# Two graph layers and a tensor product on one core: gathers in blocks of four tiles, and the radial network moved to the degree stage

## The chip, the cores and the metric

One core of one Trainium2 chip runs the whole program. The metric is the device time of one execution in microseconds (us), as the median of several runs.

## What is computed

A graph of 6,250 nodes (512 features each) and 100,000 edges whose target ids `dst` are sorted. Two graph convolution layers with layer norms come first, then a tensor product over the edges whose weights come from a small network (the radial network) of 8 numbers per edge.

```python
# graph part, twice (layer 0 and layer 1)
h   = layer_norm(h)
agg = segment_sum(dinv[src] * dinv[dst] * h[src], dst) + self term     # per target node
h   = relu(agg @ W + b + h @ lw.T + lb)
# radial network, per edge: 8 -> 64 -> 64 -> 64
e = edge_attr_8
for W in (W_mlp1, W_mlp2, W_mlp3):
    e = silu(e @ W)
# tensor product: weights e @ W_mlp4 times the sender's features, summed per target, then projected
```

## The kernel before, in words

Nodes are cut into 49 windows of 128, edges into 784 tiles of 128 (`NT`). Since `dst` is sorted, a window's edges are a range of consecutive tiles; before, ranges are kept in pairs of tiles (392 pairs). A pair on the border of two windows belongs to both. From the ids that the reference draws, the 49 ranges hold 440 pairs together, so 48 pairs are taken twice.

The stages, in the order of the profile:

1. **Degree stage** (about 48 to 207 us). VectorE writes one-hot tiles of the ids (lines 809 and 811), TensorE counts with them (line 1060), 16 tiles per turn, 49 turns.
2. **Norm stage** (to about 465 us). It writes a table of 6,272 rows of 2 KB to HBM.
3. **Layer 0** (to about 2025 us) and **layer 1** (to about 3586 us). POOL gathers the table's rows of the edges' senders, one indirect DMA of 128 rows (256 KB) per tile (line 499), with a copy of the next two index columns per pair (line 509). VectorE writes a one-hot of the targets per pair (line 888). TensorE multiplies the one-hot with the gathered rows, 4 matmuls of 512 columns per pair (line 1094), into one PSUM bank per window. The gathered rows lie in a ring of 8 pairs (`NB = 8`); POOL signals a pair as arrived when it has issued the first gather of the pair that is 3 later (`LAG = 3`). After a window's sum come, one to six windows behind, its transposes (line 1107), the dense product of 8 f32 matmuls (line 1115) and, in layer 1, a projection (line 1130) and more.
4. **Tensor product** (to the end).

The radial network runs inside layer 0: each of the 49 windows also takes one turn of it. A turn loads 2 x 512 edges (line 377, SP queue), runs three f32 matmul layers of 2 matmuls each (lines 1157, 1164, 1176), three Silu passes on ScalarE (lines 645, 652, 658), and stores the result (line 382, SP queue). The steps of a turn are spread over windows by the function `peeled`, which is given pairs of a lag and a step: in iteration w, step f with lag d works on turn w - d. Each engine has its own such list, is in order within it, and waits on semaphores. In layer 0 the SP queue's list is:

```python
peeled(sp, [(0, load_ef), (0, self_rows), (4, store_hid), (3, store_r), (3, store_tab)])
```

`load_ef(j)` waits until the matmul of layer 1 of turn j - 1 has read the same buffer (`m1`); `store_hid(j)` waits for the third Silu of turn j (`a3`). There is one buffer `ef` for each half of a turn.

Of the kernel before, what the change touches and what calls it, by code (L numbers as in the profile page):

```python
# [28 lines left out]
LAG = 3  # L29
# [17 lines left out]
def build(nc, a, out):  # L47
    with ExitStack() as ctx:
# [23 lines left out]
        src_i = sb("src_i", [P, NT + 2], I32)  # L72
# [4 lines left out]
        iota_w = sb("iota_w", [P, P])  # L77
        zeros = sb("zeros", [P, D], BF16)
# [4 lines left out]
        rng = sb("rng", [1, 2 * NW], I32)  # L83
# [18 lines left out]
        ring_h = ring[:, :].bitcast(F16).rearrange("p (b k n) -> p b k n", b=NB, k=2)  # L102
# [8 lines left out]
        extb = sb("extb", [NW, 2, NG])  # L111
        asc = sb("asc", [NW, NG])
        asc_i = sb("asc_i", [NW, NG], I32)
        rtmp = sb("rtmp", [NW, NG])
        rtmp2 = sb("rtmp2", [NW, NG])
# [22 lines left out]
        ohp_k = ohp[:, :, :, :].rearrange("p b k n -> p (b k) n")  # L138
        ring_k = ring[:, :].bitcast(F16).rearrange("p (b n) -> p b n", n=D)
        idx = sb("idx", [P, NB, 2], I32)  # L140
        tw = sb("tw", [P, 2 * D], F16)
# [12 lines left out]
        uo = sb("uo", [P, D])  # L154

# [11 lines left out]
        def s(name):  # L167
            return sem(name)
# [4 lines left out]
                                                  s("ranges_stored"), s("ranges_loaded"))  # L173
        s_cst, s_wz, s_wsc, s_rcol = s("constants_ready"), s("weights_zeroed"), s("weights_scaled"), s("ranges_ready")
# [60 lines left out]

        def pick(eng, sel, lo, hi, body):
# [21 lines left out]
        def gcn_sems(L):  # L258
# [8 lines left out]
            S["got"] = [s(f"gcn{L}_gathered{k}") for k in range(NB)]  # L267
# [14 lines left out]
        def _(sp):  # L282
# [19 lines left out]

            sp.wait_ge(s_gext, 1)
# [8 lines left out]
            sp.dma_start(rng[:, :], rng_d.rearrange("(o w) k -> o (w k)", o=1)).then_inc(s_rld, 16)  # L312
# [26 lines left out]
            for L in range(2):  # L339
# [33 lines left out]
                def load_ef(j):  # L373
                    for b in range(2):
                        if not isinstance(j, int) or j > 0:
                            sp.wait_ge(m1, j * 2 - 1 + b)
                        sp.dma_start(ef[:, b, :], a["ef_t"][:, bass.ds((j * 2 + b) * D, D)]).then_inc(ef_in[b], 16)

                def store_hid(j):
                    for b in range(2):  # L380
                        sp.wait_ge(a3, j * 2 + 1 + b)
                        sp.dma_start(hid_d[bass.ds((j * 2 + b) * 4, 4), :, :].rearrange("g p e -> p g e"),
                                     hC[:, b, :].rearrange("p (g e) -> p g e", g=4)).then_inc(hid_out[b], 16)
# [44 lines left out]
        def _(g_):  # L428
# [44 lines left out]
            def gathers_ahead(S, table, name):  # L473
# [4 lines left out]
                g_.reg_mov(d, 0)  # L478

                def body(w):  # L480
                    lo, hi = window_range(g_, w)
                    n = g_.snap(c)
                    slot, first = g_.snap(n % NB), g_.snap(lo * 2)
                    if not isinstance(w, int) or w > 0:
# [3 lines left out]
                    g_.wait_ge(S["used"], n)  # L488
                    g_.tensor_copy(idx[:, bass.ds(slot, 1), :].rearrange("p b k -> p (b k)"),
                                   src_i[:, bass.ds(first, 2)]).then_inc(S["idx_ready"], 1)  # L490
                    with g_.Fori(lo, hi) as g:  # L491
                        n = g_.snap(c)
                        copied, following, ahead = g_.snap(d), g_.snap(n + 1), g_.snap(g * 2 + 2)
                        landed = g_.snap((n + (NB - 1 - LAG)) // NB * 32)

                        def gather(b):

                            def row(k):
                                g_.indirect_dma_start(ring_h[:, b, k, :], None, table,  # L499
                                                      bass.IndirectOffsetOnAxis(idx[:, b, k:k + 1], 0)).then_inc(S["got"][b], 16)  # L500
# [10 lines left out]
                        pick(g_, g_.snap(n % NB), 0, NB, gather)  # L511
                peeled(g_, [(0, body)])
                total = g_.snap(c)
                for b in range(NB):
                    g_.wait_ge(S["got"][b], g_.snap((total + (NB - 2 - (b - 1) % NB)) // NB * 32))
# [6 lines left out]
            g_.wait_ge(s_rld, 16)  # L522
# [10 lines left out]
        def _(ac):  # L533
# [11 lines left out]

            ac.wait_ge(deg_ready, 1)
# [25 lines left out]
            ac.wait_ge(s_rld, 16)  # L572

            for L in range(2):
# [64 lines left out]

                def act1(j):  # L640
                    for b in range(2):
                        ac.wait_ge(m1, j * 2 + 1 + b)
                        if not isinstance(j, int) or j > 0:
                            ac.wait_ge(m2, j * 2 - 1 + b)
                        ac.activation(hA[:, b, :], bank[4 + b][:, :], ACT.Silu).then_inc(a1, 1)

                def act2(j):
                    for b in range(2):
                        ac.wait_ge(m2, j * 2 + 1 + b)
                        if not isinstance(j, int) or j > 0:  # L650
                            ac.wait_ge(m3, j * 2 - 1 + b)
                        ac.activation(hB[:, b, :], bank[6 + b][:, :], ACT.Silu).then_inc(a2, 1)

                def act3(j):
                    for b in range(2):
                        after(ac, hid_out[b], j, 16)
                        ac.wait_ge(m3, j * 2 + 1 + b)
                        ac.activation(hC[:, b, :], bank[4 + b][:, :], ACT.Silu).then_inc(a3, 1)
# [79 lines left out]
        def _(ve):  # L738
# [75 lines left out]
            looped(ve, degree_onehots, NT // 16)  # L814
            ve.wait_ge(deg_sum, 1)
            ve.tensor_scalar(rdeg[:, :], bank[6][:, 0:NW], 1.0, None, ALU.add).then_inc(deg_ready, 1)
# [56 lines left out]
            ve.wait_ge(s_rld, 16)  # L873

            for L in range(2):
                S = G[L]
                c = ve.alloc_register(f"dve_gcn{L}_count")
# [3 lines left out]
                def onehots(w, S=S, c=c):  # L881
                    lo, hi = window_range(ve, w)
                    ve.drain()
# [428 lines left out]
```

## Time and profile before

| what | value |
|---|---|
| time, median of 3 runs | 6053.53 us (6045.42 to 6059.21) |
| the profiled execution | 6051.76 us, of which 6049.8 us are the span of the core |
| busy in the span | PE 4824.3 us, VectorE 3123.7, POOL 3043.2, ScalarE 2430.8 |
| granted TensorE clock, mean | 0.915 |

### The profile page before, as it was taken

How to read it: one execution, taken by the hardware profiler on the slowest of the kernel's cores; microseconds unless marked ns; L12 is line 12 of the kernel's file. 1: busy time of each engine (PE TensorE's matmuls, PEld its weight loads, DVE VectorE, ACT ScalarE, POOL GpSimd, SP SyncE). 2: the span in 40 equal slices, each digit the busy share in tenths (PEclk: the TensorE clock that was granted, in tenths of full speed). 3: DMA queues.
4: the chain of work that ended last, by engine and by line, in shares of the span. 5: the costliest groups of instructions: out<-in, count | busy, mean ns of one | idle time of the engine just before them, and what ended most of it. 6: DMA issues, size and time to landing. Idle time of an engine off the chain costs nothing.

```text
span 6049.8 us, 116733 instructions
## 1 busy us (share of the span) xinstructions
PE 4824.3 (80%) x17030; PEld 2232.7 (37%) x17031; DVE 3123.7 (52%) x8807; ACT 2430.8 (40%) x6372; POOL 3043.2 (50%) x4171
## 2 busy tenths in 40 slices
PE   2105677788999666778999989999999999999998
PEld 1001123333444212334444444444444444444444
DVE  7861123334444211233334447777777777776766
ACT  0350012334445200111222236666666666666665
POOL 0246666666666476666666624444433333333332
PEclk9996568889999756788999999999999999999999
DMA  2125566667666466666666634444434444443433
GB/s 78 59 101 159 165 179 192 195 198 212 212 210 212 139 172 173 189 194 204 211 208 210 214 119 119 116 119 117 122 114 116 116 121 116 116 115 113 117 111 101
DMA packets 420667, 915.72 MB, mean 151 GB/s; under 512 B 62887, under 2 KB 170663, under 8 KB 420504
## 3 DMA queue, kind: packets, MB, share of 16 engines
q0 software_dynamic: 211200, 692.23, 39.6%
q1 hardware_dynamic: 209432, 223.12, 11.4%
q14 instruction: 25, 0.20, 0.0%
q8 instruction: 10, 0.16, 0.0%
HBM read 812.38 MB, written 102.72 MB: 151 GB/s over the span
## 4 chain that ended last, share of the span: by engine, by line
PE 33%; issue 26%; DVE 11%; ACT 7%; DVEq 6%; POOLq 6%; POOL 5%; ACTq 5%; DMA 0%; SPq 0%; another core or an unknown queue 0%
PE bank L1115 9%; PE bank L1094 6%; PE bank L1212 4%; POOL ring L499 3%; DVEq L978 3%; ACT dense_w L699 3%; PE bank L1130 2%; ACT hB L688 2%; ACTq L685 2%; DVE hA L986 2%; DVEq L988 2%; DVE hA L972 2%; PE bank L1107 2%; POOLq L491 2%; PE bank L1176 1%
## 5 line engine op out<-in xcount | busy, mean ns | idle before, releaser
L499 POOL DMA_INDIRECT ring<-tab_d,idx x1760 | 1749.4, 994 | 735.0 <-issue 715.0
L1094 PE MATMUL bank<-ring,ohp 128*128 x3520 | 1105.3, 460 | 843.7 <-POOLq L506 647.1
L1212 PE MATMUL bank<-dense_w,oh 128*128 128x512 f32 x3520 | 1618.8, 602 | 53.4 <-DVE dense_w L995 50.5
L468 POOL DMA_INDIRECT ring<-up_d,idx x880 | 880.2, 1000 | 497.8 <-POOL idx L464 347.8
L888 DVE TENSOR_TENSOR ohp<-iota_w,dst_f 128x256 f32 x880 | 377.2, 429 | 1392.0 <-PE bank L1094 707.9
L699 ACT ACTIVATE dense_w<-hA,hC 128x128 f32<-128x128 f32 x2640 | 819.5, 389 | 656.1 <-DVE hA L986 608.4
L1094 PEld LDWEIGHTS bank<-ring,ohp 128*128 x3520 | 374.2, 106 | 1556.0 <-issue 1361.1
L1212 PEld LDWEIGHTS bank<-dense_w,oh 128*128 128x128 f32 x3520 | 632.8, 189 | 844.8 <-issue 666.9
L1115 PE MATMUL bank<-dense_w,AT 128*128 128x512 f32 x1568 | 698.0, 598 | 0.3 <-issue 0.3
L464 POOL COPY idx<-src_i 128x2 int32 x440 | 80.9, 184 | 1053.5 <-DVE dense_w L995 964.6
L1202 PE MATMUL bank<-w,hC 64*128 64x256 f32 x3520 | 515.5, 403 | 34.5 <-issue 22.7
L972 DVE SCALAR_TENSOR_TENSOR hA<-ring,hC,hB 128x128 f32<-128x128 f32 x880 | 270.5, 348 | 489.0 <-ACT hB L688 418.6
L587 ACT ACTIVATE agg<-bank,dse 128x512 f32<-128x512 f32 x98 | 67.1, 685 | 1106.9 <-PE bank L1107 404.6
L995 DVE TENSOR_TENSOR dense_w<-hA,ring 128x384 f32<-128x384 f32 x880 | 483.6, 550 | 0.0
L1202 PEld LDWEIGHTS bank<-w,hC 64*128 64x128 f32 x3520 | 325.8, 186 | 325.1 <-issue 297.6
L1115 PEld LDWEIGHTS bank<-dense_w,AT 128*128 128x128 f32 x1568 | 299.2, 194 | 357.7 <-issue 357.7
L693 ACT ACTIVATE hA<-bank,hC 128x256 f32<-128x256 f32 x880 | 360.6, 458 | 19.2 <-PE bank L1202 14.7
L688 ACT ACTIVATE hB<-ring,hC 128x128 f32<-128x128 f32 x880 | 305.3, 394 | 87.8 <-issue 79.6
L980 DVE SCALAR_TENSOR_TENSOR hB<-ring,hC,hA 128x128 f32<-128x128 f32 x880 | 270.1, 348 | 34.8
L509 POOL COPY idx<-src_i 128x2 int32 x880 | 192.2, 218 | 155.4 <-PE bank L1094 106.9
L994 DVE TENSOR_TENSOR dense_w<-hA,ring 128x128 f32<-128x128 f32 x880 | 249.1, 283 | 0.0
L1055 PE MATMUL bank<-zeros 128*128 128x512 bf16 (+1 forms) x394 | 144.5, 407 | 130.9 <-DVE hw L1018 88.3
(152 smaller groups left out, 4523.6 us busy)
## 6 DMA issues: line engine op xcount, KB each, us to landing
ring<-tab_d,idx POOLq DMA_INDIRECT x1760
hC<-hid_d SPq DMA_DIRECT2D x440, 64.0 KB
tab_d<-tout SPq DMA_DIRECT2D x98, 256.0 KB, 2.1
tw<-tab_d SPq DMA_DIRECT2D x98, 256.0 KB
hid_d<-hC SPq DMA_DIRECT2D x98, 256.0 KB
ring<-up_d,idx POOLq DMA_INDIRECT x880
r_d<-r SPq DMA_DIRECT2D x49, 256.0 KB
r0w<-r_d SPq DMA_DIRECT2D x49, 256.0 KB
```

The costliest lines, as they stand in the source:

```text
L468: g_.indirect_dma_start(ring_v[:, b, k, :], None, table, bass.IndirectOffsetOnAxis(idx_t[:, b, k:k + 1], 0)).then_inc(S["got"][b], 16)
L499: g_.indirect_dma_start(ring_h[:, b, k, :], None, table, bass.IndirectOffsetOnAxis(idx[:, b, k:k + 1], 0)).then_inc(S["got"][b], 16)
L688: ins = ac.mul(q0[:, b, k, :], ring_u[:, u, k, P:2 * P], yg[:, b, 4 * k + 1:4 * k + 2])
L693: ins = ac.mul(w13[:, k, :], w_bank[k][0][:, 0:2 * P], yg[:, b, 4 * k:4 * k + 1])
L699: ins = ac.mul(msg[:, b, k, 1, P + m * P:2 * P + m * P], t2[:, k, :], yg[:, b, 4 * k + 1 + m:4 * k + 2 + m])
L888: ve.tensor_tensor(ohp[:, bass.ds(n % NB, 1), :, :].rearrange("p b k e -> p (b k) e"), iota_w[:, :].unsqueeze(1).broadcast_to([P, 2, P]), ...
L972: ve.scalar_tensor_tensor(out=q1[:, k, :], in0=u[:, k, 2 * P:3 * P], scalar=yg[:, b, 4 * k + 2:4 * k + 3], in1=q0[:, b, k, :], op0=ALU.mul ...
L995: ins = ve.tensor_tensor(msg[:, b, k, 0, P:].rearrange("p (m u) -> p m u", m=3), w13[:, k, P:2 * P].unsqueeze(1).broadcast_to([P, 3, P]), ...
L1094: ins = pe.matmul(bank[0][:, :], ohp_k[:, bass.ds(at + k, 1), :].rearrange("p b n -> p (b n)"), ring_k[:, bass.ds((at + k) * 2 + h, 1), :] ...
L1115: ins = pe.matmul(bank[3][:, :], AT[:, i, :], (WC if i < 4 else WL)[:, i % 4, :], start=(i == 0), stop=(i == 7))
L1202: ins = pe.matmul(w_bank[k][h][:, 0:2 * P], hid[k * HID:(k + 1) * HID, b, :], w4[k * HID:(k + 1) * HID, h * 2 * P:(h + 1) * 2 * P], start= ...
L1212: ins = pe.matmul(bank[h][:, :], oh[:, b, k, :], msg[:, b, k, h, :], start=False, stop=False, skip_group_check=True)
```

## The change

The graph layers work on blocks of four tiles (196 blocks, `BT = 4`) in a ring of 4 blocks (`NK = 4`). A block on the border of two windows is gathered once: its window's first visit is the last block of the window before, with a one-hot that is shifted by 65536 (so all zero) where the two windows share no block. `LAG` is 1 block: a block counts as arrived once the third gather of the next one is issued. POOL reuses a slot when the visit that follows the slot's own is done. From the reference's ids, all 48 borders share a block, so a layer gathers 196 blocks and TensorE makes 196 + 48 = 244 visits of 8 matmuls.

The radial network leaves layer 0. Its turns run beside those of the degree histogram, on each engine in a list of its own. Some small tiles now share memory with others, the histogram's bank is another, and VectorE works out the block ranges after the histogram.

The core of the diff:

```diff
-LAG = 3
+NK = 4
+BT = 4
+LAG = 1
...
             load_x(0)
+            peeled(sp, [(0, load_ef), (2, store_hid)])
...
                 if L == 0:
-                    peeled(sp, [(0, load_ef), (0, self_rows), (4, store_hid), (3, store_r), (3, store_tab)])
+                    peeled(sp, [(0, self_rows), (3, store_r), (3, store_tab)])
...
+            peeled(ac, [(0, act1), (1, act2), (2, act3)])
             ac.wait_ge(deg_ready, 1)
...
                 if L == 0:
-                    peeled(ac, [(1, act1), (1, self_high), (2, copy_at), (3, relu_r), (3, std), (3, scaled), (3, high),
-                                (0, aggregate), (2, act2), (3, act3), (4, lambda w: None)])
+                    peeled(ac, [(1, self_high), (2, copy_at), (3, relu_r), (3, std), (3, scaled), (3, high), (0, aggregate)])
...
-            looped(pe, histogram, NT // 16)
+            peeled(pe, [(0, layer1), (0, histogram), (1, layer2), (2, layer3)])
...
                 if L == 0:
-                    peeled(pe, [(2, layer2), (0, edge_sum), (1, turn), (3, layer3), (2, dense), (0, layer1),
-                                (4, lambda w: None)])
+                    peeled(pe, [(0, edge_sum), (1, turn), (2, dense)])
...
+                            g_.wait_ge(S["used"], free[b])
+                            g_.reg_mov(free[b], visited)
                             g_.wait_ge(S["idx_ready"], copied)
                             g_.reg_add(d, d, 1)
                             row(0)
+                            row(1)
+                            g_.tensor_copy(idx_b[:, (b + 1) % NK, :], src_i[:, bass.ds(ahead, BT)]).then_inc(S["idx_ready"], 1)
+                            row(2)
                             with g_.If(n > LAG):
-                                g_.wait_ge(S["got"][(b - LAG) % NB], landed)
+                                g_.wait_ge(S["got"][(b - LAG) % NK], landed)
                                 g_.nop().then_inc(S["arrived"], 1)
-                            g_.wait_ge(S["used"], following)
+                            row(3)
                             g_.reg_add(c, c, 1)
-                            g_.tensor_copy(idx[:, (b + 1) % NB, :], src_i[:, bass.ds(ahead, 2)]).then_inc(S["idx_ready"], 1)
-                            row(1)
```

On the SP queue, in the degree stage of the changed kernel, the loop over turns reads as follows (`radial1_sum` is `m1`, the first matmul layer; `radial3_act` is `a3`, the third Silu; a row marked ISA holds the wait of the transfer that follows it):

```order
L207 ISA
L323 ISA [waits radial1_sum]
L323 DMA ef<-in_ef_t_dram 16x512
L323 ISA [waits radial1_sum]
L323 DMA ef<-in_ef_t_dram 16x512
L327 ISA
L328 ISA [waits radial3_act]
L328 DMA hid_d<-hC 128x4x128
L327 REGISTER_ALU
L328 ISA [waits radial3_act]
L328 DMA hid_d<-hC 128x4x128
L207 REGISTER_ALU
```

The two loads are those of turn j, the two stores those of turn j - 2; before, the stores in a turn of layer 0 were those of turn j - 4, with the loads of other tiles between.

On TensorE, the loop over turns of the degree stage in the changed kernel (`ef_in0` and `ef_in1` are the landings of the two loads):

```order
L1126 ISA [waits ef_in0]
L1127 MATMUL bank<-ef,w 128x512 [waits radial1_act]
L1127 MATMUL bank<-ef,w 128x512 [waits radial1_act,ef_in1]
L1111 REGISTER_ALU
L1113 MATMUL bank<-ohh,ohl 128x49 [waits degree_onehot_ready]
L1113 MATMUL bank<-ohh,ohl 128x49 x7
L1111 REGISTER_ALU
L1113 MATMUL bank<-ohh,ohl 128x49 [waits degree_onehot_ready]
L1113 MATMUL bank<-ohh,ohl 128x49 x7
```

After these rows stand the second matmul layer of turn j - 1 (line 1134) and the third of turn j - 2 (line 1141); the loop before held the two histogram groups alone.

On POOL, one slot of the gather loop in the layers, first before (one pair), then changed (one block):

```order
L502 REGISTER_ALU [waits gcn0_idx_ready]
L499 DMA ring<-tab0_d,idx 128x1024
L504 COMPARE_AND_BRANCH
L505 ISA
L504 UNCONDITIONAL_BRANCH [waits gcn0_gathered5]
L507 REGISTER_ALU
L508 ISA [waits gcn0_used]
L509 COPY idx<-src_i 128x2
L499 DMA ring<-tab0_d,idx 128x1024
```

```order
L522 ISA [waits gcn0_used]
L524 REGISTER_ALU [waits gcn0_idx_ready]
L519 DMA ring<-tab0_d,idx 128x1024 x2
L527 ISA
L527 COPY idx<-src_i 128x4
L519 DMA ring<-tab0_d,idx 128x1024
L529 COMPARE_AND_BRANCH
L530 ISA
L529 UNCONDITIONAL_BRANCH [waits gcn0_gathered3]
L519 DMA ring<-tab0_d,idx 128x1024
```

Two gathers, one copy and one wait for an earlier landing per pair became four gathers, one copy and one such wait per block; the wait for a free slot moved to the slot's head.

## Rows read from the trace of the kernel before

**Rows 1.** Windows by stage: length, busy us (count) per engine, clock, DMA share, GB/s.

```profile
40.00:210.00 170.00, 51.10 (x786) 37.67 (x786) 167.54 (x230) 0.25 (x1) 0.00 (x0) 1.00 0.01 3
465.00:2025.00 1560.00, 1250.17 (x3621) 512.86 (x3621) 507.50 (x1077) 486.49 (x734) 983.20 (x1370) 0.84 0.64 191
2025.00:3586.00 1561.00, 1241.62 (x4210) 567.95 (x4210) 489.73 (x1031) 257.12 (x446) 981.50 (x1369) 0.83 0.63 190
```

**Rows 2.** Timeline, degree stage: start us, us, engine, line, operation, idle before.

```profile
120.98 0.52 PE L1060 MATMUL bank<-ohh,ohl 128*128 128x49 bf16 x8 [1.10 <-DVE ohh L811]
...
122.59 0.51 PE L1060 MATMUL bank<-ohh,ohl 128*128 128x49 bf16 x8 [1.09 <-DVE ohh L811]
```

**Rows 3.** Chain of waits in a late window of layer 0: start us, us, what.

```profile
1608.27 1.91 PE bank L1157 x4
1610.18 1.91 PE bank L1164 x4
...
1612.31 5.18 PE bank L1094 x24
...
1618.58 1.72 PE bank L1176 x4
```

**Rows 4.** Timeline, same stretch: ScalarE's Silu passes and SP's issues.

```profile
1609.49 1.21 SPq L377 DMA_DIRECT2D ef<-in_ef_t_dram  x2
...
1616.03 1.08 SPq L382 DMA_DIRECT2D hid_d<-hC  x2
...
1623.96 1.09 ACT L652 ACTIVATE hB<-bank 128x512 f32<-128x512 f32 x2
...
1624.93 1.09 ACT L658 ACTIVATE hC<-bank 128x512 f32<-128x512 f32 x2
```

**Rows 5.** DMA issues on the page: count, KB each, median us from issue to landing.

```profile
tab_d<-tout SPq DMA_DIRECT2D x98, 256.0 KB, 2.1
...
xin<-in_x_dram SPq DMA_DIRECT2D x48, 256.0 KB, 2.8
```

**Rows 6.** Windows in layer 0, columns as in rows 1.

```profile
520.00:560.00 40.00, 24.70 (x55) 6.92 (x56) 5.53 (x13) 0.00 (x0) 29.54 (x41) 0.54 0.59 167
700.00:800.00 100.00, 66.26 (x156) 22.89 (x156) 16.63 (x37) 4.63 (x8) 69.79 (x98) 0.57 0.61 173
800.00:900.00 100.00, 72.20 (x195) 27.72 (x194) 25.61 (x56) 19.90 (x30) 65.68 (x91) 0.71 0.62 181
...
1800.00:2000.00 200.00, 189.80 (x605) 83.56 (x604) 88.23 (x180) 102.22 (x156) 105.56 (x148) 1.00 0.64 195
```

**Rows 7.** The gathers' group on the page: count | busy us, mean ns | idle before.

```profile
L499 POOL DMA_INDIRECT ring<-tab_d,idx x1760 | 1749.4, 994 | 735.0 <-issue 715.0
```

**Rows 8.** Timeline of POOL in window 0 of layer 0.

```profile
573.62 0.95 POOL L499 DMA_INDIRECT ring<-tab_d,idx  x1 [0.30 <-issue]
574.57 0.19 POOL L509 COPY idx<-src_i 128x2 int32 x1
574.91 0.97 POOL L499 DMA_INDIRECT ring<-tab_d,idx  x1 [0.15 <-issue]
578.33 0.94 POOL L499 DMA_INDIRECT ring<-tab_d,idx  x1 [2.44 <-issue]
```

**Rows 9.** Windows of line 499 alone: length, POOL busy us (gathers), clock, DMA share, GB/s.

```profile
480.00:640.00 160.00, 104.23 (x106) 0.60 0.61 173
660.00:1480.00 820.00, 482.65 (x490) 0.81 0.65 192
1480.00:1950.00 470.00, 260.67 (x260) 0.97 0.69 212
2220.00:3021.00 801.00, 483.25 (x488) 0.81 0.65 194
```

**Rows 10.** Windows, late halves of layers 0 and 1, columns as in rows 1.

```profile
1480.00:1950.00 470.00, 439.01 (x1374) 193.45 (x1373) 202.48 (x421) 223.28 (x337) 297.11 (x413) 0.97 0.69 212
...
3021.00:3485.00 464.00, 434.04 (x1645) 219.26 (x1644) 193.13 (x400) 116.32 (x204) 295.87 (x413) 0.98 0.68 211
```

More of the change, by code:

```diff
@@ L266, in gcn_sems @@
             S = {k: s(f"gcn{L}_{k}") for k in names}
-            S["got"] = [s(f"gcn{L}_gathered{k}") for k in range(NB)]
+            S["got"] = [s(f"gcn{L}_gathered{k}") for k in range(NK)]
             return S
@@ L478, in gathers_ahead @@
                 g_.reg_mov(d, 0)
+                free = [g_.alloc_register(f"pool_{name}_free{b}") for b in range(NK)]
+                for b in range(NK):
+                    g_.reg_mov(free[b], NK)
                 def body(w):
-                    lo, hi = window_range(g_, w)
+                    lo, hi = block_range(g_, w)
                     n = g_.snap(c)
-                    slot, first = g_.snap(n % NB), g_.snap(lo * 2)
+                    slot, first = g_.snap(n % NK), g_.snap(lo * BT)
                     if not isinstance(w, int) or w > 0:
@@ L544, in _, with act1, act2, act3 @@
             ac.nop().then_inc(s_wsc, 1)
+            def act1(j):
+                for b in range(2):
+                    ac.wait_ge(m1, j * 2 + 1 + b)
+                    if not isinstance(j, int) or j > 0:
+                        ac.wait_ge(m2, j * 2 - 1 + b)
+                    ac.activation(hA[:, b, :], bank[4 + b][:, :], ACT.Silu).then_inc(a1, 1)
+            def act2(j):
+                for b in range(2):
+                    ac.wait_ge(m2, j * 2 + 1 + b)
+                    if not isinstance(j, int) or j > 0:
+                        ac.wait_ge(m3, j * 2 - 1 + b)
+                    ac.activation(hB[:, b, :], bank[6 + b][:, :], ACT.Silu).then_inc(a2, 1)
+            def act3(j):
+                for b in range(2):
+                    after(ac, hid_out[b], j, 16)
+                    ac.wait_ge(m3, j * 2 + 1 + b)
+                    ac.activation(hC[:, b, :], bank[b][:, :], ACT.Silu).then_inc(a3, 1)
+            peeled(ac, [(0, act1), (1, act2), (2, act3)])
             ac.wait_ge(deg_ready, 1)
@@ L1059, in degrees @@
                 for t in range(8):
-                    ins = pe.matmul(bank[6][:, 0:NW], ohl[:, b, t, :], ohh[:, b, t, :], start=False, stop=False,
+                    ins = pe.matmul(bank[2][:, 0:NW], ohl[:, b, t, :], ohh[:, b, t, :], start=False, stop=False,
                                     skip_group_check=True)
@@ L1067, in histogram, with layer1, layer2, layer3 @@
                 degrees(j, 1)
-            touch(bank[6][:, 0:NW], NW, True)
-            looped(pe, histogram, NT // 16)
-            touch(bank[6][:, 0:NW], NW, False).then_inc(deg_sum, 1)
+            def layer1(j):
+                for b in range(2):
+                    pe.wait_ge(ef_in[b], j * 16 + 16)
+                    if not isinstance(j, int) or j > 0:
+                        pe.wait_ge(a1, j * 2 - 1 + b)
+                    pe.matmul(bank[4 + b][:, :], w1[:, :], ef[:, b, :], start=True, stop=True).then_inc(m1, 1)
+            def layer2(j):
+                for b in range(2):
+                    pe.wait_ge(a1, j * 2 + 1 + b)
+                    if not isinstance(j, int) or j > 0:
+                        pe.wait_ge(a2, j * 2 - 1 + b)
+                    pe.matmul(bank[6 + b][:, :], w2[:, :], hA[:, b, :], start=True, stop=True).then_inc(m2, 1)
+            def layer3(j):
+                for b in range(2):
+                    pe.wait_ge(a2, j * 2 + 1 + b)
+                    if not isinstance(j, int) or j > 0:
+                        pe.wait_ge(a3, j * 2 - 1 + b)
+                    pe.matmul(bank[b][:, :], w3[:, :], hB[:, b, :], start=True, stop=True).then_inc(m3, 1)
+            touch(bank[2][:, 0:NW], NW, True)
+            peeled(pe, [(0, layer1), (0, histogram), (1, layer2), (2, layer3)])
+            touch(bank[2][:, 0:NW], NW, False).then_inc(deg_sum, 1)
+            pe.wait_ge(a3, NG // 4)
             pe.wait_ge(s_big, 16 * len(W))
             pe.wait_ge(deg_ready, 1)
-            pe.wait_ge(s_rld, 16)
+            pe.wait_ge(s_blocks, 1)
             for L in range(2):
```

205 lines of the change are left out of this document (108 added, 97 removed).

## The prediction

> **What bounds the kernel now.** I read the windows by stage first. The degree stage keeps VectorE busy for 167.5 of 170 us and TensorE for 51 [rows 1]; the timeline shows TensorE waiting for each one-hot, one group of 8 small matmuls every 1.61 us (120.98 to 122.59), so 98 groups take 98 x 1.61 = 158 us [rows 2]. The two layers take 1560 and 1561 us and no engine fills them: TensorE 1250, POOL 983 [rows 1]. The windows of the gathers split them in two. Early, POOL sets the pace: in window 0 a gather comes every 160 / 106 = 1.51 us, though it takes 0.98 [rows 9]. The POOL timeline shows why: a pair needs 0.95 + 0.19 + 0.97 plus gaps of 0.15 and 0.30, so 2.6 us or 1.3 per gather, and now and then there is a hole, here 2.44 us in place of 0.30, which the profile puts to nothing but "issue" [rows 8]. The holes are worth 1.51 - 1.30 = 0.21 us per gather. Late, TensorE is busy for 439 of 470 us in layer 0 and 434 of 464 in layer 1 [rows 10]: there it sets the pace, with windows of few edges and much dense work.
>
> **The change, part by part.** The sum is made against the profiled execution, 6051.8 us, 1.8 below the median of the runs shown.
>
> *The radial network in the degree stage.* A turn on TensorE is now layer 1 of turn j, the 16 small matmuls, layer 2 of turn j - 1, layer 3 of turn j - 2: 1.91 + 0.52 + 0.51 + 1.91 + 1.72 = 6.57 us at full clock [rows 2, 3]. VectorE's 3.22 us per turn lie beside that. If nothing else held it, the stage would last 49 x 6.57 = 322 us. But the queues tie a turn to the next one. On SP, the loads of turn j + 1 stand behind the stores of turn j - 2. Those wait for the third Silu of turn j - 2, that for layer 3, which is the last work of TensorE's turn; and TensorE's next turn begins with layer 1, which waits for the load. So between the end of one turn's matmuls and the start of the next one's there lie, one after another:
>
> - three Silu passes, the second of the middle layer and two of the last; four of them take from 1623.96 to 1626.02, 0.515 each, so 1.55 us [rows 4];
> - the issue of the second store, half of the 1.08 us that two take: 0.54 us [rows 4];
> - the load itself, from issue to landing. The page gives no landing for it; the nearest rows are 2.1 us for a store and 2.8 us for a load, both of 256 KB [rows 5]. It is only 32 KB, but stands in the queue behind two stores of 256 KB; I take the middle, 2.45 us, and keep both ends.
>
> That is 4.54 us (4.2 to 4.9) in which TensorE has nothing to do, 49 times. In layer 0 the same steps had four windows of lag and TensorE had other work between; that cover is gone.
>
> The waits also cost clock. In layer 0, stretches in which TensorE alternates between bursts and waits ran at a mean granted clock of 0.54, 0.57 and 0.71, the stretch without waits at 1.00 [rows 6]. The new turn, one long burst and one long wait, is nearest to the rows at 0.57 and 0.71; I take 0.67, so that the matmuls need 6.57 / 0.67 = 9.81 us. The turn is 9.81 + 4.54 = 14.35 us, the stage 49 x 14.35 = 703 us, and the term **+545 us** (703 - 158). Its ends: 11.1 us per turn at full clock, 49 x 11.1 = 544 us, +386; 13.14 + 4.54 = 17.7 us at half clock, 866 us, +708.
>
> A page of the Trainium skill speaks against this part of the change: "TensorE: Matmul & The Clock Gate", section "HAM oscillation — how this bites in real kernels", tells of a kernel whose matmul bursts alternate with waits for transfers and which falls back to the low clock in every one of them. By that rule each turn would begin at 1.2 GHz, and the term would lie toward its upper end of +708. The rows at 0.54 and 0.57 agree with the rule, that at 0.71 only in part [rows 6].
>
> *Gathers.* From the reference's ids, a layer falls from 880 gathers (the 1760 of both layers [rows 7]) to 196 x 4 = 784: 2 more in window 0, 48 fewer in windows 1 to 24, 50 fewer in windows 25 to 48. A gather stays 256 KB and 0.98 us; the copies halve, 0.1 us per block, which I leave out. I keep the holes at 0.21 us per gather.
>
> *Layer 0.* Window 0: +2 x 1.51 = +3 us. Windows 1 to 24: 48 gathers at 820 / 490 = 1.67 us, -80 us [rows 9]. In those windows 820 - 490 x 1.51 = 80 us lie over the free cadence, partly window ends, partly slots that a TensorE busy with the radial network freed late; I take 30 of them as gone. Windows 25 to 48: they took 470 / 24 = 19.6 us each. TensorE loses 1.91 + 1.91 + 1.72 = 5.54 us of radial work per window, and the visits add matmuls: 79 visits of 8 are 632, 135 pairs of 4 were 540, and 92 at 5.18 / 24 = 0.216 us are +20 us, 0.8 per window [rows 3]; it would need 14.9 us. POOL needs 220 / 24 = 9.2 gathers x 1.51 + 3.3 us of window end (80 / 24) = 17.2 us and becomes the bound: 24 x (17.2 - 19.6) = -58 us. After the last gather TensorE still has three windows' work, now without 5.54 us of radial work each: -17. Sum **-182 us**, with ends of -135 (nothing but POOL's share) and -250 (TensorE's 14.9 us throughout, -113 in place of -58).
>
> *Layer 1.* No radial work leaves it. Windows 1 to 24: at most -48 x 1.64 = -79 us [rows 9]; but TensorE, near its limit in the later ones, gets 96 more matmuls there (136 visits x 8 - 248 pairs x 4), +21 us. I take -48. Windows 25 to 48 are TensorE's, so its 92 more matmuls count: +20 [rows 3, 10]. **-28 us** (-80 to +20).
>
> The block ranges on VectorE, about a dozen tiny operations, lie beside the longer TensorE stage and cost nothing; without that cover they would be some 3 us. The norm stage and the tensor product keep their instructions. One-hots of four tiles in place of two, and the 48 shifted ones per layer, lie on VectorE, which is busy for 508 of 1560 us [rows 1].
>
> Sum: 6051.8 + 545 - 182 - 28 = **6387 us**.
>
> **The rivals.**
>
> 1. *The turn runs at TensorE's own pace* (the side of faster). The mechanism is the load of turn j + 1: should it land before layer 3 of turn j - 2 ends, the stage is 322 us, +164, and the whole 6052 + 164 - 210 = 6006 us. It decides at a turn of (158 + 210) / 49 = 7.5 us: below it the change gains. For it: the load itself is small. Against it: the order of the SP queue, in which it cannot be issued before that layer's Silu. Chance 0.10 (the other terms may be off too).
> 2. *Full clock.* The burst of 6.57 us holds the clock up through the wait. +386 - 210: 6228 us. For it: the stretch at 0.71 contains full-clock bursts [rows 6]. Chance 0.14.
> 3. *Half clock.* Each turn starts and stays at 1.2 GHz, as window 0 nearly does [rows 6]. +708 - 210: 6550 us. Chance 0.14.
> 4. *The holes go.* POOL's loop shrinks from eight slots to four, with half the branches and waits per gather. The page "Runtime: NRT & Kernel Launch", section "Instruction fetch mechanics", names a taken branch out of the fetched part of a program as a stall. No run here shows that this is what a hole is. Without holes the gathers gain 784 x 0.21 = 165 us in layer 0, and about 80 in layer 1, where TensorE is the next limit: 6387 - 245 = 6142 us. Chance 0.12.
>
> That the blocks are gathered twice after all is excluded by the ids: at all 48 borders the two windows share a block.
>
> **How the numbers follow.** The forecast has 0.50, the rivals 0.10, 0.14, 0.14 and 0.12. The range runs from rival 4 to rival 3, 6140 to 6550; the tenth for rival 1 and as much beyond the ends are left out. A measurement tells 0.2% (12 us) from no change. Faster is rival 1, 0.10; within 12 us 0.02; slower 0.88.
>
> **What would show it.** In the profile after: the degree stage over 500 us long, with TensorE idle once per turn before line 1127 and that idle time ended by the load `ef`; the SP queue waiting there for the third Silu; a granted clock between 0.5 and 1.0 in that stage; 1568 gathers; late windows of layer 0 near 17 us and of layer 1 near 20. A turn under 7.5 us would make the sign wrong; gathers much below 1.4 us each would make the layers' terms too small.

## The result and the profile after

The changed kernel takes **6245.74 us** (6237.48 to 6260.12, 8 runs) against 6047.50 us (6040.62 to 6059.21, 8 runs): a ratio of 1.0328 (95% interval 1.0316 to 1.0339). The forecast was 6387, with a range of 6140 to 6550. The direction and the mechanism were right; the loss is 198 us where 335 were forecast.

The profiled execution took 6236.75 us, of which 6235.0 are the span. First the windows by stage (length, busy us and count of PE, PEld, VectorE, ScalarE and POOL, granted clock, DMA share, GB/s). The degree stage with the radial turns is the first row, layers 0 and 1 the second and third, which answer to [rows 1]:

```profile
60.00:750.00 690.00, 457.50 (x1314) 184.29 (x1313) 159.59 (x203) 157.01 (x280) 0.00 (x0) 0.69 0.14 39
1035.00:2303.00 1268.00, 949.15 (x3226) 413.90 (x3226) 493.13 (x930) 206.00 (x343) 842.25 (x1030) 0.87 0.64 193
2303.00:3768.00 1465.00, 1202.93 (x4401) 581.96 (x4401) 475.14 (x877) 254.09 (x442) 837.35 (x1030) 0.89 0.60 184
```

TensorE is busy for two thirds of the degree stage, at a granted clock of 0.69; before, VectorE filled that stage. The stage now ends (VectorE reads the finished histogram) at 765.50 us, before at 207.04: +558 us. From the first gather of a layer to that of the next stage, layer 0 takes 1268 us and layer 1 1465; measured in the same way they took 1559 and 1558 before: -292 and -93. The norm stage (+5) and the tensor product (+7) hardly moved. The sum, 558 + 5 - 292 - 93 + 7 = 185 us, is the difference between the two spans.

The waits of TensorE, then of SP, in the degree stage (engine, line, waited for: us in total, times, longest):

```profile
PE bank L1127 <- DMA ef<-in_ef_t_dram: 232.5, 46, 5.3
SPq L328 <- ACT hC L587: 557.0, 46, 13.2
```

TensorE waits once per turn from the fourth turn on, before layer 1 and for the load `ef`, 5.05 us each time; SP spends most of the stage at the head of the stores, waiting for the third Silu. The chain of waits through one turn (start us, us, what):

```profile
296.48 1.73 PE bank L1141 x4
...
298.79 0.60 ACT hC L587
...
299.55 0.41 SPq L328
...
300.23 0.41 SPq L328
...
301.17 1.92 DMA ef<-in_ef_t_dram
...
303.22 3.77 PE bank L1127 x4
306.99 0.78 PE bank L1113 x16
307.77 3.59 PE bank L1134 x4
311.36 2.44 PE bank L1141 x4
```

This is the loop that the prediction drew: layer 3 (line 1141), Silu, the two stores, the load, layer 1 (line 1127) of the next turn. It also shows what the wait costs beyond itself. In each of these turns layer 1 takes 3.77 us where it took 1.91 before [rows 3], so it runs at 1.2 GHz; layer 2 (line 1134) begins at 1.2 GHz; only layer 3 comes back to 1.7 to 2.4 us.

The gathers, on the page and in the windows of line 519 alone (length, POOL busy us and gathers, clock, DMA share, GB/s), answer to [rows 7, 9]; the windows are window 0, windows 1 to 24, windows 25 to 48, first of layer 0, then of layer 1:

```profile
L519 POOL DMA_INDIRECT ring<-tab_d,idx x1568 | 1562.1, 996 | 848.3 <-issue 464.0
```

```profile
1035.00:1205.00 170.00, 112.18 (x117) 0.68 0.62 178
1205.00:1894.00 689.00, 446.18 (x448) 0.86 0.66 196
1894.00:2251.00 357.00, 223.50 (x220) 0.99 0.69 213
2303.00:2472.00 169.00, 111.93 (x116) 0.68 0.63 180
2472.00:3231.00 759.00, 448.19 (x449) 0.86 0.63 190
3231.00:3677.00 446.00, 219.75 (x220) 1.00 0.63 197
```

Layer 0 went from 1.67 us per gather to 689 / 448 = 1.54 in windows 1 to 24, and its 24 late windows take 357 / 24 = 14.9 us each. Before, it was 470 / 24 = 19.6 by the stretch in [rows 9], which leaves out 17 us at the end; from first to last gather the 24 windows took 486.7 us, 20.3 each. The late windows once more, of all engines, layers 0 and 1 of the change and then layer 1 before, from first to last gather:

```profile
1894.00:2251.00 357.00, 334.26 (x1230) 156.17 (x1230) 208.95 (x407) 98.69 (x165) 244.81 (x298) 0.99 0.69 213
...
3231.00:3677.00 446.00, 446.00 (x1790) 232.39 (x1789) 200.20 (x382) 120.24 (x210) 238.08 (x298) 1.00 0.63 197
```

```profile
3021.80:3500.60 478.80, 448.48 (x1706) 226.97 (x1704) 199.61 (x413) 120.85 (x211) 307.22 (x428) 0.98 0.68 211
```

In both layers TensorE sets the pace there: 334 of 357 us, and all 446 us of layer 1, where it had been idle for 30 of 479 before.

### The profile page after: what moved, and what is told of

It reads as the page before. It is cut to its first block, busy times and chain, and to the rows that moved or that the text cites. A ratio compares the mean times of both kernels' runs of the same rounds, so it can differ in the third digit from the quotient of the medians.

```text
span 6235.0 us, 105652 instructions
## 1 busy us (share of the span) xinstructions
PE 4907.1 (79%) x17414; PEld 2290.9 (37%) x17415; DVE 3103.0 (50%) x8522; ACT 2313.9 (37%) x6273; POOL 2758.4 (44%) x3491
## 4 chain that ended last, share of the span: by engine, by line
PE 36%; issue 21%; DVE 10%; ACT 7%; DVEq 7%; POOL 6%; ACTq 5%; DMA 3%; POOLq 2%; another core or an unknown queue 2%; SPq 1%
PE bank L1168 8%; PE bank L1203 8%; POOL ring L519 4%; PE bank L1269 3%; PE bank L1127 3%; PE bank L1218 3%; DVEq L1031 3%; PE bank L1134 3%; ACT hB L710 3%; ACT dense_w L721 2%; DVE hA L1039 2%; ACTq L707 2%; DVEq L1041 2%; DVE hA L1025 2%
## 5 line engine op out<-in xcount | busy, mean ns | idle before, releaser
L519 POOL DMA_INDIRECT ring<-tab_d,idx x1568 | 1562.1, 996 | 848.3 <-issue 464.0
L1168 PE MATMUL bank<-ring,ohp 128*128 x3904 | 1082.4, 436 | 811.4 <-POOLq L531 603.4
L1168 PEld LDWEIGHTS bank<-ring,ohp 128*128 x3904 | 417.6, 107 | 1457.1 <-issue 1152.3
L929 DVE TENSOR_TENSOR ohp<-iota_w,dst_f 128x512 f32 x392 | 266.9, 693 | 973.2 <-PE bank L1168 574.5
L481 POOL COPY idx<-src_i 128x2 int32 x440 | 81.3, 185 | 1062.8 <-DVE dense_w L1048 971.9
L461 POOL TENSOR_TENSOR tn<-tn,v_g 128x512 f32<-128x512 f32 x49 | 60.9, 1265 | 874.5 <-ACT tn L607 874.5
L1259 PEld LDWEIGHTS bank<-w,hC 64*128 64x128 f32 x3520 | 310.0, 188 | 328.0 <-issue 295.5
L1127 PE MATMUL bank<-ef,w 16*128 16x512 f32 x196 | 183.0, 1085 | 261.8 <-DMA ef<-in_ef_t_dram 261.8
L831 DVE TENSOR_TENSOR ohl<-iota,ring 128x1024 bf16<-128x1024 f32 x98 | 119.7, 1222 | 529.8 <-PE bank L1113 529.8
```

The lines of the kernel that those rows point to most:

```text
L519: g_.indirect_dma_start(ring_h[:, b, k, :], None, table, bass.IndirectOffsetOnAxis(idx_b[:, b, k:k + 1], 0)).then_inc(S["got"][b], 16)
L1127: pe.matmul(bank[4 + b][:, :], w1[:, :], ef[:, b, :], start=True, stop=True).then_inc(m1, 1)
L1168: ins = pe.matmul(bank[0][:, :], ohp_b[:, bass.ds(at, 1), k, :].rearrange("p b n -> p (b n)"), ring_b[:, bass.ds(slot, 1), k, h, :].rearra ...
L1259: ins = pe.matmul(w_bank[k][h][:, 0:2 * P], hid[k * HID:(k + 1) * HID, b, :], w4[k * HID:(k + 1) * HID, h * 2 * P:(h + 1) * 2 * P], start= ...
```

## The experiments

The theory to test: the degree stage is long because the load of a turn is issued behind stores that wait for the end of the turn before, and the wait also lowers TensorE's clock. And, of the layers: both the blocks and the radial network's leaving were needed for layer 0's gain.

**1. The stores one turn later in SP's list.**

```diff
-            peeled(sp, [(0, load_ef), (2, store_hid)])
+            peeled(sp, [(0, load_ef), (3, store_hid)])
```

> The stores of a turn move one turn later in SP's list, so that the load of turn j + 1 no longer stands behind the stores of turn j - 2; nothing else changes. If the chain store, load, layer 1 is what holds a turn (14.46 us on average: 5.05 us of waiting for ef and 9.4 us of matmuls at a granted clock of 0.70), the wait goes, the clock returns to 1.00, a turn is 6.57 us and the degree stage falls from 711 to 49 x 6.57 + 10 = 332 us: 6246 - 379 = 5867 us, range 5850 to 5900. Rival, the load is late by itself, whatever stands before it: it lands 2 us after its issue and would still come after layer 3, no change, 6246 us. Rival, the clock is low in this stage for another reason than the waits: a turn is 6.57 / 0.70 = 9.4 us, the stage 461 us, 5996 us.

Measured: 5831.55 us, ratio to the kernel before 0.9648 (0.9622 to 0.9674). One number in one list turns 3.3% slower into 3.5% faster. The time is below its range of 5850 to 5900, because the turn is shorter than the expectation had it. The stage's window and its only wait for `ef` in 60 to 330 us:

```profile
60.00:330.00 270.00, 269.51 (x1276) 113.48 (x1275) 150.25 (x183) 150.27 (x268) 0.00 (x0) 1.00 0.33 95
```

```profile
PE bank L1127 <- DMA ef<-in_ef_t_dram: 0.5, 1, 0.5
```

TensorE is busy for 269.5 of 270 us at full clock. A turn is 5.96 us on average (5.95 once the stage is under way), not 6.57, in the main because the 16 histogram matmuls take 0.59 us when they run back to back, while two groups of 8, each after a wait, had shown 0.51 + 0.52 [rows 2]. Layers 0 and 1 are unchanged (1269 and 1462 us). Both rivals fall: the load is not late by itself, and the clock is not low for another reason.

**2. The wait filled with work, the chain left as it is.** The edit adds, as the last step of TensorE's turn,

```diff
+            def fill(j):
+                for _ in range(20):
+                    pe.matmul(bank[3][:, :], zeros[:, 0:P], zeros[:, :], start=True, stop=True, skip_group_check=True)
...
-            peeled(pe, [(0, layer1), (0, histogram), (1, layer2), (2, layer3)])
+            peeled(pe, [(0, layer1), (0, histogram), (1, layer2), (2, layer3), (2, fill)])
```

> The changed kernel with 20 matmuls of zeros (128x512 bf16, into a bank that nothing else uses there) at the end of each turn on TensorE, ahead of the wait for ef: work added, of about 4.3 us at full clock, into the wait of 5.05 us. If the waits pull the clock down, the fill keeps it at 1.00, a turn is 6.57 + 5.05 = 11.6 us at most (the chain of Silu, store and load is not shortened), and the stage falls from 711 to about 570 us: 6105 us, range 6070 to 6160. Rival, the clock does not follow the waits: the fill runs at 0.5 to 0.7 of full clock, takes 6 to 8.6 us, sticks out of the wait, and the stage grows by 50 to 170 us: 6300 to 6420 us.

Measured: 6107.25 us, ratio 1.0100 (1.0073 to 1.0127). TensorE's timeline, and the stage's window:

```profile
303.94 3.66 PE L1138 MATMUL bank<-hA,w 128*128 128x512 f32 x4
...
309.15 4.48 PE L1124 MATMUL bank<-zeros 128*128 128x512 bf16 x20
314.34 1.97 PE L1131 MATMUL bank<-ef,w 16*128 16x512 f32 x4 [0.71 <-DMA ef<-in_ef_t_dram]
316.25 0.59 PE L1113 MATMUL bank<-ohh,ohl 128*128 128x49 bf16 x16
316.67 1.96 PE L1138 MATMUL bank<-hA,w 128*128 128x512 f32 x4
318.47 1.88 PE L1145 MATMUL bank<-hB,w 128*128 128x512 f32 x4
320.19 4.48 PE L1124 MATMUL bank<-zeros 128*128 128x512 bf16 x20
```

```profile
60.00:600.00 540.00, 508.29 (x2196) 216.19 (x2196) 153.56 (x186) 153.67 (x274) 0.00 (x0) 0.93 0.17 49
```

Twenty useless matmuls per turn make the kernel 138 us faster than the changed one. Layer 1 is back at 1.97 us. About half of the turns take 11.0 us, 5.95 of work and the unchanged chain of 5.1; the others take 12.7 us, because the clock still falls in them and layer 2 (line 1138) takes up to 3.66 us. The mean is 11.85 us. In the changed kernel a turn takes 14.9 us from the fourth on (14.46 over all 49, since the first three hardly wait): 5.95 are work at full clock, 5.05 the wait, and the remaining 3.9 are clock that the wait lost. The fill brings back 3.05 of them per turn, some 140 us in the 46 turns that wait.

**3. The other cure: layer 1 at the end of TensorE's turn,** with SP's list as the change has it.

```diff
-            peeled(pe, [(0, layer1), (0, histogram), (1, layer2), (2, layer3)])
+            peeled(pe, [(0, histogram), (1, layer2), (2, layer3), (0, layer1)])
```

> The changed kernel with the stores where they are in SP's list, but with layer 1 at the end of TensorE's turn in place of its start: histogram, layer 2, layer 3, layer 1. The chain from the end of layer 3 over the Silu, the two stores' issue and the load (5.05 us) then runs beside layer 1, the histogram, layer 2 and the next layer 3 (5.95 us at full clock), so TensorE should not wait. If the chain is the cause, a turn is 5.95 us as with the later stores, the stage about 295 us, the time 5832 us, range 5815 to 5860. Rival, the stores disturb the loads or the Silu passes wherever they stand: the gain is only part of that, 5950 to 6200 us.

Measured: 5941.01 us, ratio 0.9829 (0.9808 to 0.9850): 109 us above the forecast and 9 below the range of the rival. The timeline shows why:

```profile
253.80 1.97 PE L1127 MATMUL bank<-ef,w 16*128 16x512 f32 x4 [1.07 <-DMA ef<-in_ef_t_dram]
255.03 0.60 ACT L574 ACTIVATE hA<-bank 128x512 f32<-128x512 f32 x1 [4.58 <-PE bank L1127]
...
256.30 1.08 ACT L581 ACTIVATE hB<-bank 128x512 f32<-128x512 f32 x2
...
257.25 1.11 ACT L587 ACTIVATE hC<-bank 128x512 f32<-128x512 f32 x2
...
258.05 1.09 SPq L328 DMA_DIRECT2D hid_d<-hC  x2
...
259.66 0.91 SPq L323 DMA_DIRECT2D ef<-in_ef_t_dram  x2
```

Layer 3 had ended at 252.7, but its Silu (line 587) starts only at 257.25. ScalarE's list begins with the first Silu, which now waits for layer 1 at the end of the turn, and the third stands behind it. The wait had moved from SP's list to ScalarE's; I had not looked there. The turn was 8.30 us on average.

**4. The same with ScalarE's list turned too.**

```diff
-            peeled(ac, [(0, act1), (1, act2), (2, act3)])
+            peeled(ac, [(1, act2), (2, act3), (0, act1)])
```

> The run with layer 1 at the end of TensorE's turn, with ScalarE's list turned in the same way: second Silu, third Silu, first Silu. In that run the third Silu stood on ScalarE behind the first, which waits for layer 1 at the end of the turn, so the store and the load were late again and a turn took 8.3 us. If that is why it fell short, nothing but the list of ScalarE has to change: a turn of 5.95 us, no wait for ef, the stage about 295 us long, the time 5835 us, range 5815 to 5855. Rival, the stores before the loads cost in any order: 5941 us as before this change of the list.

Measured: 5876.44 us, beside 6084.55 us of the kernel before on the same chip: ratio 0.9653 (0.9637 to 0.9669), the same as experiment 1's 0.9648. The time itself lies above the range of 5815 to 5855, but on this chip the kernel before is slower too; the ratio times 6047.50 is 5838 us. The stage's window is as full:

```profile
60.00:330.00 270.00, 267.70 (x1211) 115.21 (x1209) 143.96 (x174) 137.21 (x261) 0.00 (x0) 0.99 0.32 92
```

So the stores cost nothing where they stand. What cost was the cycle: one turn's last matmul, and behind it the first need of the next turn. Two unlike ways of breaking it bring the same time.

**5 and 6. Each half of the change alone.** Experiment 5 has the blocks, and the radial network in layer 0 with the lists of the kernel before:

```diff
-            peeled(pe, [(0, layer1), (0, histogram), (1, layer2), (2, layer3)])
+            looped(pe, histogram, NT // 16)
...
-                    peeled(pe, [(0, edge_sum), (1, turn), (2, dense)])
+                    peeled(pe, [(2, layer2), (0, edge_sum), (1, turn), (3, layer3), (2, dense), (0, layer1),
+                                (4, lambda w: None)])
```

> The blocks of four tiles alone: the radial network goes back into layer 0, as in the kernel before. The degree stage should be 158 us again and layer 1 as in the changed kernel, 87 us shorter than before. If the blocks themselves made most of the 291 us that layer 0 lost (fewer gathers, each with fewer POOL instructions and so fewer holes), layer 0 is about 115 us shorter than before, since its late windows are then TensorE's at 15 + 5.5 = 20.5 us: 6047 - 87 - 115 = 5845 us, range 5810 to 5880. Rival, most of those 291 us came from the radial network's leaving: layer 0 is within 30 us of before, and the time about 5940 us.

Experiment 6 is the reverse, the kernel before with its pairs, and the radial network in the degree stage with the changed kernel's lists:

```diff
-            looped(pe, histogram, NT // 16)
+            peeled(pe, [(0, layer1), (0, histogram), (1, layer2), (2, layer3)])
...
-                    peeled(pe, [(2, layer2), (0, edge_sum), (1, turn), (3, layer3), (2, dense), (0, layer1),
-                                (4, lambda w: None)])
+                    peeled(pe, [(0, edge_sum), (1, turn), (2, dense)])
```

> The move of the radial network alone: pairs of tiles as in the kernel before, 440 per layer, the radial network in the degree stage with the changed kernel's order. The degree stage should end 558 us later than before, as in the changed kernel, and layer 1 be as before. If the blocks made most of layer 0's gain, POOL holds its windows with the old cadence of 1.56 to 1.67 us per gather and layer 0 loses only some 60 us: 6047 + 558 - 60 = 6545 us, range 6500 to 6590. Rival, the radial network's leaving made most of it: layer 0 loses about 200 us, 6405 us.

Measured: 5913.91 us, ratio 0.9783 (0.9755 to 0.9810), for the blocks alone, and 6530.38 us, ratio 1.0805 (1.0775 to 1.0836), for the move alone. The first is outside its range of 5810 to 5880 and nearer to its rival's 5940; the second is within its range. The layers, from first gather to first gather:

| kernel | layer 0, us | layer 1, us |
|---|---|---|
| before | 1559 | 1558 |
| blocks alone | 1497 (-63) | 1471 (-87) |
| move alone | 1486 (-74) | 1557 (-1) |
| both (the change) | 1268 (-292) | 1465 (-93) |

In layer 0 the halves bring 63 + 74 = 137 us, and together 292. For the blocks I expected -115 and got -63. The late windows of layer 0 (25 to 48), first with the blocks alone, then with the move alone:

```profile
1427.00:1904.00 477.00, 463.95 (x1515) 207.43 (x1514) 208.74 (x406) 230.65 (x349) 241.21 (x298) 0.98 0.59 187
```

```profile
2005.00:2463.00 458.00, 368.42 (x1148) 169.62 (x1149) 208.09 (x436) 100.14 (x165) 309.21 (x428) 0.86 0.65 195
```

With the blocks alone TensorE is full (464 of 477 us), as before. With the move alone it is not (368 of 458, at a clock of 0.86); it waits there for POOL to signal a pair (us in total, times, longest):

```profile
PE bank L1117 <- POOLq L507: 64.1, 44, 3.8
```

So POOL with its pairs holds the window. There are two limits, and each hides what the other's removal would bring. Beside experiment 1 the first run also answers whether the move is worth it at all: the blocks alone give 5914, the blocks with a well-ordered move 5832.

**7. Is it the block of four, or that each tile comes once?** The changed kernel with blocks of two tiles in eight slots (with block ranges that are the pairs' own, and two gathers in a pass of POOL's loop in place of four; TensorE then has 1760 matmuls per layer in place of 1952):

```diff
-NK = 4
-BT = 4
-LAG = 1
+NK = 8
+BT = 2
+LAG = 3
```

> The changed kernel with blocks of two tiles in eight slots in place of four tiles in four: each tile is still gathered once (784 gathers per layer), TensorE has 1760 matmuls per layer in place of 1952, and POOL passes through its loop twice as often. A hole in POOL's gathers came every 10 gathers before and every 16 after, in both cases after some 75 to 80 instructions of POOL's sequencer. If it is that count that brings a hole, the holes return: window 0 takes 116 x 1.55 = 180 us in place of 170, layer 0 about 1340 us in place of 1268, layer 1 about as now (TensorE's late windows gain 20 us, the early ones lose as much): 6246 + 72 = 6318 us, range 6280 to 6350. Rival, a hole comes per gather or per time, whatever POOL's loop is: window 0 stays at 170 us, and with fewer matmuls layer 0 is 1250 us and layer 1 1440: 6203 us.

Measured: 6322.44 us, ratio 1.0456 (1.0439 to 1.0474), 4 us from the forecast. Layer 0 and its window 0:

```profile
1031.00:2380.00 1349.00, 985.23 (x3034) 412.69 (x3034) 517.94 (x1125) 206.35 (x343) 890.45 (x1225) 0.80 0.61 181
1031.00:1209.00 178.00, 99.63 (x216) 27.20 (x216) 23.80 (x56) 0.00 (x0) 125.47 (x173) 0.52 0.59 168
```

From pairs gathered twice at the borders (1486, experiment 6) to pairs gathered once it is -137 us in layer 0, and to blocks of four another -81. In layer 1 the steps are -82 and -9. With pairs window 0 takes 180 / 116 = 1.55 us per gather, against 178 / 114 = 1.56 before and 170 / 116 = 1.46 in the change, each from its first gather to that of window 1.

**8, 9 and 10. What is a hole?** In the changed kernel a hole looks as before [rows 8], but is longer and rarer; POOL's timeline in window 0:

```profile
1058.14 0.98 POOL L519 DMA_INDIRECT ring<-tab_d,idx  x1 [0.16 <-DMA ring<-tab_d,idx]
1059.42 0.95 POOL L519 DMA_INDIRECT ring<-tab_d,idx  x1 [0.30 <-issue]
1063.94 0.94 POOL L519 DMA_INDIRECT ring<-tab_d,idx  x1 [3.58 <-remote]
1065.19 0.95 POOL L519 DMA_INDIRECT ring<-tab_d,idx  x1 [0.30 <-issue]
```

In this hole, as in that of [rows 8], POOL's sequencer goes through several instructions in a row at 0.7 us each that elsewhere take 0.03 to 0.14. Sequencer instructions of over 0.6 us, counted in the traces from the first to the last gather of each layer, are 322 in both layers before, 93 in the change and 94 to 111 in the six other runs with its gather loop, and 273 with pairs in eight slots. The count is rough: in the hole of [rows 8] the delays lie between the instructions, and none is counted.

The trace also records the transfers that load instructions. The page of the changed kernel has 36 packets of them in the whole execution (first fence: queue, packets, MB, share). In window 0 (1035 to 1205 us), which has seven holes, the gathers' queue is the only one that moves anything (second fence):

```profile
q8 instruction: 11, 0.18, 0.0%
q14 instruction: 25, 0.20, 0.0%
```

```profile
q0 software_dynamic: 9217, 30.22, 62.2%
```

So these holes are not waits for such a transfer, which speaks against the stall that rival 4 named. Three runs tried to find what brings the holes.

Two tiles in four slots (`NK = 4`, `BT = 2`, `LAG = 1`):

> As the run with two tiles in eight slots, but with four slots: POOL executes the same instructions per gather, while the code of its loop is half as long, and half the ring is left unused. Window 0 alone is compared, since later windows suffer from the short ring. If the count of executed instructions brings the holes, window 0 takes 180 us as with eight slots (1.55 us per gather). Rival, the length of the loop's code brings them: the holes are gone or as rare as in the changed kernel, and window 0 takes 116 x 1.30 to 1.46 = 151 to 170 us.

Measured: 7391.5 us in one run. There are only 3 slow steps in both layers, but the test is not clean: window 0 took 244 us, because POOL now waits for landings. Its timeline has the same two waits in each pair:

```profile
1063.89 0.98 POOL L519 DMA_INDIRECT ring<-tab_d,idx  x1 [1.27 <-DMA ring<-tab_d,idx]
1065.58 0.95 POOL L519 DMA_INDIRECT ring<-tab_d,idx  x1 [0.71 <-PE bank L1163]
```

With a lag of one pair the wait for an earlier landing comes too soon; with a lag of one block of four gathers it did not show. A POOL that waits in every pair may have no holes for that reason. Both readings I had written down missed.

Twelve empty instructions more in each pass (`g_.nop()` after the second gather):

> The changed kernel with 12 empty instructions of POOL's sequencer more in each pass of the gather loop (30 in place of 18), after the second gather of a block. If a hole comes after some 75 executed instructions, it comes every 2.5 blocks in place of every 4, so every 10 gathers: window 0 takes 116 x (1.27 + 0.33) = 185 us in place of 170, and layer 0 some 50 to 70 us more, beside what the empty instructions take themselves where the gathers do not cover them. Rival, one hole per round of the four slots, whatever is executed: a hole every 16 gathers still, window 0 at 170 us but for those instructions' own time.

Measured: 6237.21 us in one run, holes every 16 to 20 gathers. The trace has no row for the added instructions, and window 0 took 168 us, so I can't say that they were executed; the run decides nothing.

Twelve instructions more in the code of each slot, never executed:

```diff
                             row(2)
+                            with g_.If(n > NT):
+                                for _ in range(12):
+                                    g_.memset(pid_i[:, :], 0)
                             with g_.If(n > LAG):
```

> The changed kernel with 12 instructions more in the code of each of the four slots of POOL's gather loop, behind a branch that is never taken: the code of the loop becomes about as long as that of eight slots, and what is executed grows by one branch per block. With pairs, eight slots had some 125 to 170 slow sequencer instructions (about 0.7 us each) per layer, four slots none; the changed kernel has some 40. If the length of the loop's code brings the holes, they come as often as with eight slots of pairs or more: layer 0 is 50 to 90 us longer, the time 6300 to 6340 us. Rival, code that is not executed costs nothing: 6246 us, within 15 us.

Measured: 6289.48 us in one run, beside 6084.55 of the kernel before on the same chip: 1.034, no different from the change's 1.033. Layer 0 took 1299 us, in experiment 4 on the same chip 1295. The slow steps in both layers are 142: more than the 93 to 111 of the seven runs with the loop as it was, but far from the 273 of the eight slots. So longer code may bring a few more, one run can't tell, but the mere length of the loop's code does not account for the holes of eight slots. That pairs in eight slots bring them back is shown; what a hole is stays open.

## Why the prediction was right, and where it was not

**The degree stage** was forecast at 703 us and +545; it ends 558 us later. The mechanism, the order of the SP queue, is shown by experiments 1, 3 and 4 together. A turn was forecast at 14.35 us and took 14.9 from the fourth on; that the first three hardly wait brings the stage nearer to the forecast, and that is luck. The wait was 5.05 us, not 4.54: in the turn shown, from the end of layer 3 (298.21) to the end of the Silu that the first store needs (299.39) it is 1.18 us, not 1.55; from there to the load's issue (301.17) 1.78, not 0.54, because both stores and SP's steps between them lie on the chain; and the load takes 1.92, not 2.45. The matmuls took 9.86 us, forecast 9.81. That agreement is luck too: their full-clock length is 5.95, not 6.57, so the clock cost them 3.9 us where I had 3.2. The stage's mean clock, 0.69 for the 0.67 that I took, counts the waits as well; over the matmuls alone it comes to 5.95 / 9.86 = 0.60.

**The clock** was the doubtful number, and the middle between the rivals was right. Every waiting turn begins at 1.2 GHz (layer 1 at 3.77 us) and ends at 2.4 GHz (layer 3 at 1.73 us in the first turn shown, at 2.44 in the second, where it begins at the lower level). The Trainium skill's page "TensorE: Matmul & The Clock Gate", section "HAM oscillation — how this bites in real kernels", has every burst after a wait start at the low clock. The trace agrees for the start of every waiting turn. That a turn also stays there to its end was the prediction's reading, and the upper end of the term, +708, was too high. Experiment 2 brought back most of what the clock cost: 138 us.

**The sign** hung on a turn of 7.5 us. Rival 1 said what would happen below it, and experiment 1 built that case: 5.96 us, and a kernel that is faster than before. It was excluded in the change for the reason given, the order of the SP queue.

**Layer 0 was the step that failed:** the term of -182 measured -292, beyond even the end of -250 (by its own terms that end is -237: -113 in place of -58). Window 0 gave -8 (forecast +3), windows 1 to 24 gave -141 (forecast -110), windows 25 to 48 gave -130 (forecast -58), the rest after the last gather -13 (forecast -17). Two assumptions were wrong. The first is "I keep the holes at 0.21 us per gather". Counted in the traces, gaps over 1.2 us between two gathers of one window add up to 204 us before and 89 after; in 71 and 40 us of them POOL waits for a slot that TensorE has to free. The rest, the holes, is 133 us for 880 gathers before, 0.15 each, and 50 us for 784 after, 0.06 each. In window 0 they changed least (29 and 22 us), in windows 1 to 24 they fell from 79 to 19 us, in the late ones from 25 to 9. The second follows from it: "POOL becomes the bound" in the late windows, with 17.2 us each. They took 14.9, TensorE's own pace, which the prediction had worked out and put at the end of the range; and they had taken 20.3 before, not 19.6. The sign that the prediction named for terms that are too small, gathers much below 1.4 us each, did not show: they took 1.46 us in window 0 and 1.54 in windows 1 to 24. Rival 4, no holes, came true in part, from window 1 on, while the rest of the forecast held. Experiment 7 shows that this hung on the loop over four tiles: with pairs, layer 0 is 81 us longer.

**Layer 1** was forecast at -28 and measured -93. Window 0 gave -8, windows 1 to 24 -54 (forecast -48), windows 25 to 48 -33 (forecast +20), the rest +2. In the late windows I added 20 us for TensorE's 92 more matmuls, but over these windows TensorE was busy for 448 us before and 446 after: the gathers' matmuls took 134 and then 139 us, at a clock of 0.98 and then 1.00, and the rest a little less. Its 30 us of waiting went. The whole forecast was too slow by 6387 - 6246 = 141 us, against the medians: -110 from layer 0, -65 from layer 1, +13 from the degree stage, +12 from the norm stage and the tensor product, and 9 us because the sum was made on one execution of each.

## What to carry to other kernels

When a pipelined loop moves to a place with less work around it, its lags have to be chosen anew, on every engine and on every queue: go once around the cycle from the last instruction of a turn to the first of the next, and ask in each in-order list what stands ahead of it. Here one lag on SP was worth 414 us (6246 to 5832), and the same mistake was waiting in ScalarE's list. And when two limits lie close together, the price of each half of a change says little about the whole: here 63 and 74 us made 292.

## What was not expected of the hardware

A wait of 5 us per turn cost TensorE another 3.9 us through its clock, and 20 matmuls of zeros, 4.48 us of useless work per turn, bought 3.05 of them back: 138 us of the whole kernel. Without the fill the clock came back within each turn, with layer 2 or 3, after the same wait every time. With it, the waits are 0.8 us at most, and the clock still fell in about every second turn.

POOL's holes depend on the shape of the loop that issues the gathers: in window 0 some 2.4 us every 10 gathers with pairs in eight slots, some 3.3 us every 16 with blocks in four, each from several sequencer steps of 0.7 us. They are not waits for a recorded transfer of instructions, the length of the code does not account for them, and what brings them is open.
